# A causal attention and FFN kernel whose opening loads its position band in two rounds and runs its first work in another order

**Profiler page.** One profiled execution on the slowest core, in us unless ns is written; L12 is line 12 of the kernel. 1 busy time (PEld: TensorE's weight loads), 2 busy tenths in 40 slices (PEclk: granted clock), 3 DMA queues, 4 the chain that ended last, 5 costly groups with the idle time before them and its releaser, 6 DMA issues.

```text
span 2115.4 us, 76117 instructions
## 1 busy us (share of the span) xinstructions
PE 2054.7 (97%) x29965; PEld 1388.0 (66%) x29965; DVE 1883.9 (89%) x4973; ACT 1768.0 (84%) x2671; POOL 1800.9 (85%) x1492
## 2 busy tenths in 40 slices
PE   4999999999999999999999999999999999999997
PEld 2566666666666666666666666666666666666676
DVE  6898889999999999999999999999999998888867
ACT  4889988888888888888888888888888888888865
POOL 3678888988988988988988988988988988888883
PEclk9999999999999999999999999999999999999999
DMA  7111122313223322223322323323223322222271
GB/s 185 42 52 52 52 65 72 82 50 74 65 67 74 82 52 72 65 65 77 82 50 74 65 65 77 79 50 77 65 65 77 77 52 66 58 58 69 62 148 37
DMA packets 337924, 147.98 MB, mean 70 GB/s; under 512 B 173344, under 2 KB 336800, under 8 KB 337568
## 3 DMA queue, kind: packets, MB, share of 16 engines
q1 hardware_dynamic: 337568, 143.12, 28.4%
HBM read 25.04 MB, written 43.06 MB: 32 GB/s over the span
## 4 chain that ended last, share of the span: by engine, by line
PE 53%; DVE 28%; issue 10%; POOL 3%; ACT 2%; DMA 2%; SPq 1%; DVEq 1%; POOLq 0%; ACTq 0%
PE score_ps L826 10%; DVE row_max L1971 7%; PE misc L779 7%; PE misc L916 6%; PE misc L918 5%; PE misc L917 5%; PE max_ps L873 5%; PE score_ps L832 3%; DVE v_calc L1944 3%; DVE tail L2022 3%; DVE score_ps L1989 3%; PE misc L797 2%; PE misc L949 2%; POOL probs L2768 2%; PE misc L954 2%
## 5 line engine op out<-in xcount | busy, mean ns | idle before, releaser
L2768 POOL TENSOR_TENSOR probs<-probs_f,probs 128x1024 f16<-128x1024 f32 (+3 forms) x704 | 1119.4, 1601 | 198.4 <-ACT probs L1443 193.5
L1423 ACT ACTIVATE probs_f<-score_ps,score_unit 128x1024 f32<-128x1024 f32 (+3 forms) x704 | 620.5, 881 | 240.0 <-DVE score_ps L1989 111.1
L1971 DVE TENSOR_REDUCE row_max<-max_ps 128x2 f32<-128x1024 f32 (+1 forms) x634 | 624.6, 1002 | 5.5 <-PE max_ps L882 5.3
L1443 ACT CAST probs<-probs_f 128x1024 f16<-128x1024 f32 (+3 forms) x704 | 574.2, 816 | 17.8
L916 PE MATMUL misc<-v_pair,probs 128*128 128x65 f16 x4608 | 439.3, 193 | 0.8 <-DVE o_norm L2001 0.5
L917 PE MATMUL misc<-v_pair,probs 128*128 128x64 f16 x4608 | 438.2, 193 | 0.0
L918 PE MATMUL misc<-v_pair,probs 128*128 128x65 f16 x4608 | 437.4, 193 | 0.0
L916 PEld LDWEIGHTS misc<-v_pair,probs 128*128 128x128 f16 x4608 | 416.7, 97 | 26.6 <-issue 19.4
L917 PEld LDWEIGHTS misc<-v_pair,probs 128*128 128x128 f16 x4608 | 417.7, 97 | 0.7
L918 PEld LDWEIGHTS misc<-v_pair,probs 128*128 128x128 f16 x4608 | 417.9, 97 | 0.0
L779 PE MATMUL misc<-xT,w_split 128*128 128x512 f16 x1512 | 361.1, 381 | 0.9 <-DVE v_calc L1944 0.9
(11 more groups left out here) (291 smaller groups left out, 3731.3 us busy)
## 6 DMA issues: line engine op xcount, KB each, us to landing
v_pair<-v_calc SPq DMA_DIRECT2D x64, 516.0 KB, 3.9
o_scratch<-o_stage SPq DMA_DIRECT2D x128, 256.0 KB, 3.3
xh<-x SPq DMA_DIRECT2D x56, 128.0 KB, 3.0
x_res<-x SPq DMA_DIRECT2D x56, 128.0 KB, 3.0
out<-tail SPq DMA_DIRECT2D x56, 128.0 KB, 1.7
shift_all<-shift_row SPq DMA_DIRECT2D x256, 1.0 KB
probs<-wqkv SPq DMA_DIRECT2D x3, 1024.0 KB, 7.7
probs<-band_scratch SPq DMA_DIRECT2D x8, 144.0 KB, 3.9
```

Of the source, the lines that this page charges most:

```text
L1423: nc.scalar.activation(dst, score_ps[t % 2][:, :, 0:width], ACT.Exp, scale=score_unit[:]).then_inc(exp_done, 1)
L1443: nc.scalar.copy(dst, src).then_inc(hi_done, 1)
L1971: last = dve.tensor_reduce(dst[:, :, i % 4:i % 4 + 1], tile[:, :, col:col + width], AX.X, ALU.max)
L2768: pool.tensor_tensor(low, copy_of(par + ahead, t)[:, 0:2 * width], high, ALU.subtract).then_inc(lo_done_pool, 1)
```

**Old kernel.**

- median of three executions: 2115.11 us
- the profiled execution's own time, and its span: 2117.22 us, 2115.4 us
- busy share of PE (TensorE) over the span: 97%
- DVE (VectorE), ACT (ScalarE), POOL (GpSimd): 89%, 84%, 85%
- PE busy in 30 to 35 us, in 35 to 40 us: 1.84 us, 1.76 us of 5 each
- granted TensorE clock in 35 to 40, in 40 to 45, in 45 to 50 us: 0.56, 0.76, 1.00
- PE busy in 70 to 80 us: 10.00 us of 10

**Reference program.**

```python
rel = pos[None, :] - pos[:, None]
bias = rel_table[jnp.clip(rel + 16, 0, 32)]            # one value per distance and head
q, k, v = (einsum('btc,hcd->bhtd', h, W) for W in (Wq, Wk, Wv))
scores = einsum('bhtd,bhsd->bhts', q, k) / 8 + bias    # causal, others -inf
out = softmax(scores) @ v, heads joined, @ Wp + bp
x = x + layernorm(out)
r = sigmoid(xr @ W_r.T); kk = square(relu(xk @ W_k.T)) # xr, xk mix each token with the one before it
x = x + layernorm(r * (kk @ W_v.T))
```

**Modification.** On SyncE the store of the bands is issued ahead of the load of the next token tile; the load of the band is made in two rounds, the first pair of heads ahead of the third weight matrix, the other seven pairs behind it. On ScalarE the first scaling of `bandT` and that of the other seven pairs of `band` come after the casts of the second q and k, the cast of the first k ahead of the first scaling, and the casts `split_rest(0)` and `split_rest(2)` come later. On VectorE the search for the third weights' largest value (`find_top(2)`) comes after the first q's low part, one `head_low` moves ahead of the set-up of `shift_unit`, and the steps of the token tile's norm are spread in another way. The work itself is the same, but for eight more DMA issues.

```diff
--- before.py
+++ after.py
@@ -549,13 +549,14 @@
                                  band_src[k][:].rearrange("h (o j) -> h o j", o=1).to_broadcast([H, REPEAT, ROW])
                                  ).then_inc(band_out, 16)
 
-            def load_bands():
+            def load_bands(start, end):
                 held(band_out, 32)
+                held(band_in, 16 * 8 if start else 0)
                 for first in range(0, P, REPEAT):
                     r, within = first // D, first % D
                     for h in range(2):
-                        sp.dma_start(band[D * h + within:D * h + within + REPEAT, :, r, :],
-                                     shifted(0, first)[:, h::2, 0:WIN]).then_inc(band_in, 16)
+                        sp.dma_start(band[D * h + within:D * h + within + REPEAT, start:end, r, :],
+                                     shifted(0, first)[:, 2 * start + h:2 * end:2, 0:WIN]).then_inc(band_in, 16)
 
             def load_bandT():
                 held(band_out, 32)
@@ -580,10 +581,11 @@
                 load_shift(-1, 1, 1, 0)
 
             def opening_part():
+                store_bands()
                 load_head(NB)
-                store_bands()
+                load_bands(0, 1)
                 load_weights(2)
-                load_bands()
+                load_bands(1, NPAIR)
                 load_bandT()
                 load_projection()
                 load_small()
@@ -1524,7 +1526,7 @@
 
             def scale_band(pairs):
                 act.wait_ge(vec_setup, QK_READY)
-                act.wait_ge(band_in, 16 * 8)
+                act.wait_ge(band_in, 16 * 16 if pairs.start else 16 * 8)
                 nc.scalar.activation(band_bf[:, pairs], band[:, pairs], ACT.Copy, scale=band_unit[:]).then_inc(band_scaled, 1)
 
             def scale_bandT(heads):
@@ -1547,24 +1549,24 @@
                 head_high(g, g * P, head_ps[g % 4])
             def opening_part():
                 high_part("q0", -1, 0, -2)
+                high_part("k0", -1, 0, -2)
                 scale_band(slice(0, 1))
-                high_part("k0", -1, 0, -2)
                 high_part("q1", -1, 0, -2)
-                scale_bandT(slice(0, 2))
                 high_part("k1", -1, 0, -2)
                 split_rest(1)
-                split_rest(0)
                 high_part("q0", -1, 1, -1)
-                scale_band(slice(1, NPAIR))
                 shift(-1, 1, 1, 0)
                 high_part("q1", -1, 1, -1)
+                split_rest(0)
                 split_values()
                 high_part("k0", -1, 1, -1)
                 high_part("k1", -1, 1, -1)
+                scale_bandT(slice(0, 2))
+                scale_band(slice(1, NPAIR))
+                values_high("v0", -1, 0)
+                head_parts(-2)
+                values_high("v1", -1, 0)
                 split_rest(2)
-                head_parts(-2)
-                values_high("v0", -1, 0)
-                values_high("v1", -1, 0)
                 values_high("v0", -1, 1)
                 values_high("v1", -1, 1)
                 exponential(-1, 1, 1, 0)
@@ -2257,28 +2259,28 @@
             head_low(2, 2 * P, head_ps[2])
             head_low(3, 3 * P, head_ps[3])
             def opening_part():
+                head_low(4, 4 * P, head_ps[0])
                 first_shift_unit()
-                find_top(2)
-                head_low(4, 4 * P, head_ps[0])
+                statistics("xh", xh[:], 0, xh_in, 16)
+                root_step("xh", 0, 0)
                 head_low(5, 5 * P, head_ps[1])
+                root_step("xh", 0, 1)
                 head_low(6, 6 * P, head_ps[2])
+                root_step("xh", 0, 2)
                 head_low(7, 7 * P, head_ps[3])
                 low_part("q0", -1, 0, -2)
-                statistics("xh", xh[:], 0, xh_in, 16)
-                root_step("xh", 0, 0)
+                find_top(2)
                 low_part("k0", -1, 0, -2)
-                root_step("xh", 0, 1)
                 low_part("q1", -1, 0, -2)
                 low_part("k1", -1, 0, -2)
                 maxima(-1, 1, 1, 0)
                 maxima(-1, 1, 1, 1)
                 maxima(-1, 1, 1, 2)
                 maxima(-1, 1, 1, 3)
+                root_step("xh", 0, 3)
                 low_part("q0", -1, 1, -1)
-                root_step("xh", 0, 2)
                 maxima(-1, 1, 1, 4)
                 row_tops(1, 1, top_ps)
-                root_step("xh", 0, 3)
                 diag_tops(1, 1)
                 root_step("xh", 0, 4)
                 v_scales(0)
```

**Predicted.** The prediction took the bands' landing to bound the opening, with ScalarE waiting for the first band and bandT. Its terms, -4.7 - 0.3 + 1.1, sum to -3.9 us: 2111.2 us, range 2108.8 to 2114.2.

**Outcome.** Change in run time: -0.15%.

The changed kernel took 2112.55 us (median of 20 executions, 2110.77 to 2114.16), the kernel before 2115.90 us (20 executions, 2114.22 to 2116.66). The ratio is 0.9985, with a 95% interval of 0.9979 to 0.9991: 3.35 us less, between 1.9 and 4.4 us. The profiled execution took 2112.78 us, its span is 2111.0 us.

The account below looks back on a forecast made before the run.

Parts of the forecast that it names:

- within 0.2%: Whole kernel: the time changes by at most 0.2% (border 2110.9 us), chance 0.49, against 0.44 faster and 0.07 slower.
- The path: bandT's landing bounds the opening, and the casts can be done near 32.: ScalarE's opening: without the 4.96 us wait for bandT both k casts are done near 32, maxima about 6 us earlier.
- The third weights, issued near 25, land at 30 to 31, and the search and three low parts let the maxima start at 34.4.: VectorE's opening: loads of 5 to 6 us, search 2.29 us, low parts 0.7 us each; maxima at 34.4, not 39.06.
- The forecast's 4.7: Opening: the row maxima start 4.7 us earlier than 39.06, at about 34.4.
- 0.3 us from less of the low clock.: TensorE's opening: shorter idle spares part of the low clock of 35 to 45 us, 0.3 us more gained.
- 1.1 us given back by ScalarE's fuller value stage.: ScalarE ahead of the first value cast: bandT (0.54) and seven pairs (about 2.0) replace a 1.48 us cast, costing 1.1 us.
- What the opening gains is carried to the end nearly whole.: Behind the opening: TensorE is busy without gaps from 70 us on, so the opening's gain or loss reaches the end.

**Why the prediction was right, and where a step was off.**

The main cause of the outcome is the one wait of ScalarE that the change took out of the path. Before, the scaling of bandT waited 4.96 us for its load (3.62 us in a second trace), and the cast of the first pair's last k, and with it TensorE's fills and VectorE's row maxima, stood behind it in program order. Moving that line alone in the kernel before gave 2110.37 us against 2115.14 us; putting it back alone in the changed kernel gave 2120.53 us. The measured gain was 3.35 us (2115.90 to 2112.55), the forecast 3.9 us (2111.2 us, range 2108.8 to 2114.2), and "within 0.2%" was the likelier side: 0.16% was measured. The measured time lies 1.35 us above the forecast one; 0.79 us of this is the starting point, which the forecast took from three executions (2115.11 us).

- *The path: bandT's landing bounds the opening, and the casts can be done near 32.* Right. The last k cast moved from 37.53 to 30.55 us. The wait for the first band (2.71 us) did not have to go for that: with bandT's scaling alone moved it stayed (2.73 us), and the maxima started at 33.31, no later than with the whole change (33.72).
- *The third weights, issued near 25, land at 30 to 31, and the search and three low parts let the maxima start at 34.4.* Right as a chain, and a little too slow: issued at 24.37, there at 29.73, maxima at 33.72, since a low part costs 0.60 us in a row and not 0.7. Against 39.06 that is 5.3 us; against 37.87 in a second trace of the kernel before it is 4.2. The forecast's 4.7 lies between. It goes with the early end of its own landing: 30 to 31 would give 34.4 to 35.4, a gain of 3.7 to 4.7 us.
- *0.3 us from less of the low clock.* Not borne out on the mean. From the first row maximum to the scaling of the third weights, where the low clock falls, the kernel before took 9.18 and 8.56 us in its two traces, the changed opening 9.30, 8.55 and 8.56 us in three: means 0.07 us apart. The granted clock from 35 to 40 us was 0.56 and 0.66 before, and 0.66, 1.00 and 1.00 after. Within the changed kernel the trace with 0.66 was the one that took 0.75 us longer there, with VectorE waiting 0.22 and 0.56 us for TensorE.
- *1.1 us given back by ScalarE's fuller value stage.* The step that was mis-sized. From the scaling of the third weights to the first value cast it was 5.51 us before (48.24 to 53.75) and 5.81 us after (43.02 to 48.83): 0.30 us, and the further traces agree within 0.01 us. From there to TensorE's second transpose of `row_max`, at the opening's end, the changed opening was about 0.1 us quicker (4.33 to 4.46 us against 4.49), so some 0.2 us were given back. The forecast took the stage for nearly full. But the two scalings (2.5 us) stand in place of a cast of 1.48 us, of one of 0.41 us that moved behind the value cast, and of slack; and between the four value casts of the kernel before ScalarE was idle for 0.72, 0.99 and 0.72 us, into which the later cast of weights went.
- *What the opening gains is carried to the end nearly whole.* Only in part: there was a loss that the forecast had no term for. Two traces of before and three of the changed opening give a mean lead of 4.7 us at the second transpose (57.34 - 52.67), 4.7 us at 110 us (110.59 - 105.86), 4.0 us at 125 us (125.19 - 121.17) and 3.35 us at the end (spans 2114.25 - 2110.9). The first 0.7 us are one 6x6 scaling of VectorE, on TensorE's path, which took 1.28 us in two of the three and 0.22 us in the third and in both traces of before. Where the other 0.65 us went is open; the third of the changed traces ran with two later GpSimd instructions exchanged. So the forecast's -3.9 was near partly by luck: the opening gained more than it said, chiefly since the give-back was 0.9 us too large, and the 1.3 us lost behind the opening, which it did not have, took that back.

That long scaling is not shown to be a cost of the change: with the same opening it was 0.22 us once and 1.28 us twice. When it is long it ends with the GpSimd instruction that started about 0.1 us behind it. "SBUF — State Buffer" of the Trainium skill, section "Who interferes with whom", has VectorE's scaling among the operations that can take the port pair that the two engines share, as an exclusive lock: whoever comes first holds it for a whole instruction. The traces agree as far as the end goes: 1.28 us is the 0.11 us to the start of GpSimd's instruction and its 1.16 us. They do not show the order, for by the starts VectorE came first in all eight, by 0.10 to 0.12 us, in the long ones as in the short. That both were so close that some 10 ns decided is a guess, since 0.11 us stands beside both outcomes; an exchange of two GpSimd instructions was meant to test the lock and acted one iteration too late.

The other parts of the change did not carry the gain. Run side by side on one chip, the kernel took 2110.17 us with the loads put back as they were (seven executions), 2110.37 us with bandT's line moved alone (nine), and 2112.53 us as changed (ten, none under 2111.27); six of the seven and seven of the nine lie under 2111.27. So the two rounds bring nothing, and by these executions they cost about 2 us. Where is not shown. The traces show 0.4 to 0.5 us of it, in the start of the maxima (33.21 and 33.31 against 33.72), but these two traced executions took 2112.84 and 2111.87 us, more than their kernels' medians. The size is uncertain too: of the 20 executions behind the 2112.55 us, the first twelve have a median of 2112.96 us and the last eight one of 2111.33 us.

**What to carry to other kernels.**

In an in-order engine look at what stands behind a wait, not at the wait: here 0.54 us of scaling at 37.09 us, whose result VectorE first used at 58.10 us, held up the cast that everything waited for. Before loads are reordered, try the one line that takes the late one out of the path: here it alone gave 4.8 us (2115.14 to 2110.37), more than the whole change. A load that is moved ahead pushes another back, and here the one pushed back, the third weights, became the new last wait. A lead of a few us read from one pair of traces can be wrong by 2 us: take a second trace of each before a loss behind the change is explained.

**What the runs showed of the hardware.**

After a stretch in which TensorE was in part idle its clock fell in one trace and not in another of the same kernel; after a long idle it was low. With bandT's scaling put ahead of the last k cast again TensorE stood still for 10.12 us, and the windows (stretch, its length, busy us and instructions of PE, PEld, DVE, ACT, POOL, then the granted clock, DMA share, GB/s) show the lower of the two levels, 0.50 or 1.2 GHz:

```profile
30.00:35.00 5.00, 1.13 (x6) 0.29 (x3) 3.22 (x3) 0.46 (x1) 0.00 (x0) 0.85 1.19 226
35.00:40.00 5.00, 0.00 (x0) 0.00 (x0) 0.00 (x0) 0.00 (x0) 0.00 (x0) 0.50 1.18 211
40.00:45.00 5.00, 3.75 (x29) 2.02 (x30) 3.62 (x5) 3.95 (x4) 0.84 (x1) 0.50 1.10 334
45.00:50.00 5.00, 4.39 (x29) 1.54 (x27) 3.71 (x6) 2.09 (x4) 2.25 (x1) 0.78 0.03 3
```

The changed kernel in its first trace:

```profile
30.00:35.00 5.00, 2.14 (x29) 1.10 (x28) 5.00 (x7) 3.53 (x3) 1.15 (x2) 1.00 1.19 231
35.00:40.00 5.00, 5.00 (x26) 1.76 (x26) 4.27 (x7) 0.96 (x3) 2.29 (x1) 0.66 1.18 207
```

and in its second:

```profile
30.00:35.00 5.00, 2.69 (x32) 1.37 (x31) 5.00 (x6) 4.00 (x4) 0.31 (x2) 1.00 1.19 226
35.00:40.00 5.00, 4.24 (x32) 1.64 (x30) 4.87 (x8) 1.62 (x4) 2.92 (x1) 1.00 1.17 214
```

TensorE was busy for 2.14 and 2.69 us of the five before, and the clock fell in one and stayed at 1.00 in the other. Two groups of six equal matmuls show what the lower level costs, first in the trace where the clock fell, then in the other:

```profile
34.60 2.17 PE L781 MATMUL misc<-xT,w_split 128*128 128x512 f16 x6
...
37.44 2.04 PE L781 MATMUL misc<-xT,w_split 128*128 128x512 f16 x6
```

```profile
34.69 1.47 PE L781 MATMUL misc<-xT,w_split 128*128 128x512 f16 x6
...
36.51 1.47 PE L781 MATMUL misc<-xT,w_split 128*128 128x512 f16 x6
```

"TensorE: Matmul & The Clock Gate" of the Trainium skill, section "What's actually happening", calls the throttled state the default, which activity releases; the rows agree in that the low stretches follow ones in which TensorE was idle for a good part.

A load of 9.3 us (bandT, first trace of before, 27.75 to 37.04) took 7.9 us in the second trace of the same kernel, with the same loads ahead of it (27.9 to 35.8), and the wait that hung on it was 4.96 and 3.62 us: between two executions it differed by over 1 us.
